# Convolution and softplus set step by step, and a new order of steps in a turn

## The chip, the cores and the metric

The kernel runs on one core of one Trainium2 chip. The metric is the device time of one execution in microseconds (us); lower is better.

## The reference

A transformer block with a state-space mixer and a gated feed-forward part, each behind a modulated layer norm, over 2 sequences of 2048 tokens with 512 channels. The part around the change is the mixer:

```python
zxbcdt = u @ W_in.T                                  # 512 -> z 1024, xBC 1280, dt 16
dt = softplus(dt_raw + dt_bias)
xBC = silu(conv(xBC, W_conv) + b_conv)               # 4 taps per channel, over time
x, Bm, Cm = xBC split into 1024, 128, 128
A = -exp(A_log)
Y, _ = _ssd(X, dt * A, Bm, Cm, CHUNK)                # scan over time in chunks, 16 heads of 64
y = (Y + Dp * X) * silu(z)
y = y * rsqrt(mean(y * y) + 1e-05) * norm_w
return y @ W_out.T
```

## The kernel before

The mixer goes over both sequences in 16 turns of 256 tokens, two chunks of 128 in each. A turn n projects its own tokens (z, dt, and ten tiles of xBC of 128 channels) and at the same time finishes the scan, the gate and the output projection of the turn before it, so that all engines work on two turns at once. Each engine has a fixed list of steps, and semaphores with counts join the lists. ScalarE copies a projected tile out of PSUM with the fourth tap and the bias; VectorE adds the three other taps in place, one instruction per tap, each waiting for the one before it; ScalarE applies silu. Softplus is a chain of 15 small instructions on VectorE, each of which needs the one before it. The feed-forward part follows after the last turn and has the rest of the span (from about 1000 us).

Of the kernel before, what the change touches and what calls it, by code (L numbers as in the profile page):

```python
# [12 lines left out]
P = 128  # L13
# [290 lines left out]
def mixer_stage(nc, T, A, ff, ctx):  # L304
# [30 lines left out]
    stats_step, normed, split, conv_step, softplus_step, sums_step = (  # L335
        sem(s) for s in ("stats_step", "normed", "split", "conv_step", "softplus_step", "sums_step"))
# [245 lines left out]
    def _(act):  # L582
# [39 lines left out]
        def silu_tile(n, b, m):  # L622

            wait(act, conv_step, n, 3 * MX, 3 * (m + 1))
            x = A.xc[b][:, m, :]
            nc.scalar.activation(x, x, ACT.Silu).then_inc(silu_done, 1)
# [127 lines left out]
        def turn(n, b):  # L754
            u = before(n)
            own, bef, nxt = has_own(n), has_before(n), has_next(n)
            if bef:
                evac_x(n, u, 0)
            if own:
                evac_zdt(n, b, 0)  # L760
                evac_zdt(n, b, 1)
                evac_tile(n, b, 0)
                evac_tile(n, b, 1)
                exp_dt(n)
            if bef:
                evac_B(n, u, 0)
            if own:
                evac_tile(n, b, 2)
                silu_q(n, b)
                evac_tile(n, b, 3)  # L770
                silu_tile(n, b, 0)
            if bef:
                evac_x(n, u, 1)
            if own:
                evac_tile(n, b, 4)
            if bef:
                evac_B(n, u, 1)
            if own:
                evac_tile(n, b, 5)
                widen_extra(n)  # L780
                silu_tile(n, b, 1)
                silu_tile(n, b, 2)
                silu_tile(n, b, 3)
                evac_tile(n, b, 6)
            if bef:
                square(u, 0)
                evac_g(n, u, 0)
            if own:
                evac_tile(n, b, 7)
                widen(n, 0)  # L790
                silu_tile(n, b, 4)
                evac_tile(n, b, 8)
            if bef:
                scale_out(n, u, 0)
            if own:
                evac_tile(n, b, 9)
                silu_z(n, 0)
                silu_tile(n, b, 5)
            if bef:
                square(u, 1)  # L800
                evac_g(n, u, 1)
            if own:
                silu_z(n, 1)
                silu_z(n, 2)
                silu_tile(n, b, 6)
                widen_second(n)
                silu_z(n, 3)
                silu_tile(n, b, 7)
            if nxt:
                evac_ln(after(n), 1 - b, n)  # L810
            if own:
                silu_tile(n, b, 8)
                silu_tile(n, b, 9)
                exp_decay(n, 0, 0)
                exp_decay(n, 0, 1)
            if bef:
                scale_out(n, u, 1)
            if own:
                exp_decay(n, 1, 0)
                exp_sums(n)  # L820
                exp_decay(n, 1, 1)
# [30 lines left out]
    def _(dve):  # L852
# [28 lines left out]
        def conv(n, b, m):  # L881

            a_wait(dve, a_emptied, n, ("m", m), 1)
            for j in range(3):
                if j:
                    wait(dve, conv_step, n, 3 * MX, 3 * m + j)
                nc.vector.scalar_tensor_tensor(A.xc[b][:, m, :], A.raw[:, m, j:j + SC], A.wconv[:, m, j:j + 1],  # L887
                                               A.xc[b][:, m, :], ALU.mult, ALU.add).then_inc(conv_step, 1)

        def tails(n, b):  # L890

            if n == N - 1:
                return
            wait(dve, conv_step, n, 3 * MX, 3 * MX)
            wait(dve, tail_step, n, 2, 0)
            nc.vector.tensor_copy(A.tail[b][:], A.raw[:, :, SC:SC + 3]).then_inc(tail_step, 1)
            nc.vector.tensor_copy(A.raw[:, :, 0:3], A.tail[1 - b][:]).then_inc(tail_step, 1)
# [15 lines left out]
        def softplus(n):  # L913


            wait(dve, edt_done, n, 1, 1)
            step = [2]

            def did(ins):
                ins.then_inc(softplus_step, 1)  # L920
                step[0] += 1

                wait(dve, softplus_step, n, SP_STEPS, step[0])

            did(nc.vector.tensor_scalar(sp2[:], sp1[:], 2.0, None, ALU.add))
            did(nc.vector.reciprocal(sp2[:], sp2[:]))
            did(nc.vector.tensor_tensor(sp3[:], sp1[:], sp2[:], ALU.mult))
            did(nc.vector.tensor_tensor(sp4[:], sp3[:], sp3[:], ALU.mult))
            did(nc.vector.tensor_scalar(sp5[:], sp4[:], 1.0 / 15.0, None, ALU.mult))
            for k in (13, 11, 9, 7, 5, 3):  # L930
                did(nc.vector.scalar_tensor_tensor(sp5[:], sp5[:], 1.0 / k, sp4[:], ALU.add, ALU.mult))
            did(nc.vector.scalar_tensor_tensor(sp5[:], sp5[:], 1.0, sp3[:], ALU.add, ALU.mult))
            did(nc.vector.tensor_scalar(sp0[:], sp0[:], 0.0, None, ALU.max))
            did(nc.vector.scalar_tensor_tensor(sp5[:], sp5[:], 2.0, sp0[:], ALU.mult, ALU.add))

            nc.vector.tensor_tensor(A.a[:], sp5[:], A.negA[:].unsqueeze(1).broadcast_to([P, NC, H]),
                                    ALU.mult).then_inc(softplus_step, 1)
# [142 lines left out]
        def first():  # L1080
# [3 lines left out]
            conv(n, b, 0)  # L1084
            conv(n, b, 1)
            conv(n, b, 2)
            softplus(n)
            measure_extra(n)
            conv(n, b, 3)
            setup.vector_turn0(dve, 0)  # L1090
            sums(n)
            conv(n, b, 4)
            conv(n, b, 5)
# [3 lines left out]
            conv(n, b, 6)  # L1097
            norm(after(n), n, 0)
            norm(after(n), n, 1)
            conv(n, b, 7)  # L1100
            conv(n, b, 8)
            conv(n, b, 9)
# [10 lines left out]
        def turn(n, b):  # L1113
            u = before(n)
            own, bef, nxt = has_own(n), has_before(n), has_next(n)
            if bef:
                mask_G(u)
                scores(u, 0, 0)
                scores(u, 0, 1)
                read_yoff(n, u, b, 0, 0)  # L1120
                scores(u, 1, 0)
                read_yoff(n, u, b, 0, 1)
                read_ydiag(u, 0, 0)
            if own:
                conv(n, b, 0)
                dt_first(n, b)
                conv(n, b, 1)
            if bef:
                read_ydiag(u, 0, 1)
                decay_X(n, u, 0)  # L1130
                gate(n, u, b, 0)
                read_state(u, b, 0, 0)
            if own:
                conv(n, b, 2)
            if bef:
                read_state(u, b, 0, 1)
            if own:
                conv(n, b, 3)
                softplus(n)
            if bef:  # L1140
                scores(u, 1, 1)
                low_g(n, u, 0)
            if nxt:
                stats(after(n), 0)
            if bef:
                read_yoff(n, u, b, 1, 0)
            if nxt:
                stats(after(n), 1)
            if own:
                measure_extra(n)  # L1150
                sums(n)
                conv(n, b, 4)
                conv(n, b, 5)
                conv(n, b, 6)
                conv(n, b, 7)
            if bef:
                read_ydiag(u, 1, 0)
            measure(n, 0)
            if bef:
                read_yoff(n, u, b, 1, 1)  # L1160
                read_ydiag(u, 1, 1)
                decay_X(n, u, 1)
                gate(n, u, b, 1)
            if nxt:
                norm(after(n), n, 0)
            if own:
                conv(n, b, 8)
            if bef:
                low_g(n, u, 1)
            if nxt:  # L1170
                norm(after(n), n, 1)
            if bef:
                read_state(u, b, 1, 0)
            if own:
                diff(n, 0, 0)
                conv(n, b, 9)
                diff(n, 0, 1)
                diff(n, 1, 0)
                measure_second(n)
            if nxt:  # L1180
                split_h(after(n), n, 0)
            if own:
                tails(n, b)
            if nxt:
                split_h(after(n), n, 1)
            if own:
                diff(n, 1, 1)
# [50 lines left out]
    def _(pe):  # L1238
# [190 lines left out]
        def turn(n, b):  # L1429
            u = before(n)  # L1430
            own, bef, nxt = has_own(n), has_before(n), has_next(n)
            if bef:
                scores_G(n, u, b)
            if own:
                project_zdt(n, 0)
            if bef:
                y_off(u, b, 0, 0)
            if own:
                project_zdt(n, 1)
            if bef:  # L1440
                transpose_x(n, u, b, 0)
                y_off(u, b, 0, 1)
# [3 lines left out]
            if bef:  # L1446
                y_diag(n, u, 0, 0)
# [16 lines left out]
            if bef:  # L1464
                transpose_B(n, u, b, 1)
                y_off(u, b, 1, 0)
# [4 lines left out]
            if own:  # L1471
                project_tile(n, 7)
            if bef:
                y_diag(n, u, 1, 0)
            if own:
                cumulate(n)
                project_tile(n, 8)
            if bef:
                project_out(n, u, 0)
            if own:  # L1480
                project_tile(n, 9)
            if bef:
                y_off(u, b, 1, 1)
            if own:
                turn_flag(n)
            if bef:
                y_diag(n, u, 1, 1)
            if own:
                project_z(n, 0)
            if bef:  # L1490
                states(n, u, 1, 0)
            if own:
# [7 lines left out]
            if bef:  # L1500
                states(n, u, 1, 1)
            if own:
                project_z(n, 3)
            if bef:
                project_out(n, u, 1)

        def drain(project):
# [5 lines left out]
            wait(pe, split, N, 2 * NC, 2 * NC)  # L1513
            project(0, 0)
# [510 lines left out]
```

## Time and profile before

| what | before |
|---|---|
| time, median of 3 runs | 1528.4 us (1525.9 to 1530.46) |
| time of the profiled execution | 1528.36 us |
| its span, first to last instruction | 1526.6 us |
| TensorE matmul busy | 1476.9 us (97%) |
| VectorE busy | 1200.0 us (79%) |
| ScalarE busy | 615.5 us (40%) |
| GpSimd busy | 314.2 us (21%) |
| convolution steps on VectorE, line 887 | 480 instructions, 228.1 us, 484 ns each |
| mean granted TensorE clock | 0.990 |

A share of busy time is a mean over the span: VectorE is nearly full in the mixer and half idle in the feed-forward part. The rows further down give the start of an instruction, its duration and, in square brackets, how long its engine stood idle ahead of it and what ended that; "issue" is idle time for which the profile shows no releaser. Rows that stand for several instructions (x3) were merged. Starts are counted from the start of the span.

### The profile page before, as it was taken

Reading aid. Unit: us, or ns where it says so; the run is one execution under the profiler, and the core shown is the slowest. Engines: PE = TensorE matmul, PEld = TensorE weight load, DVE = VectorE, ACT = ScalarE, POOL = GpSimd, SP = SyncE. Lnnn points to the kernel's source line nnn. Section 1 sums busy time; section 2 is a strip of 40 time slices with the busy share of each in tenths; the row PEclk is TensorE's granted clock in tenths of the full one; section 3 lists DMA queues with packets and bytes.
Section 4 is the critical chain, followed back from the end, with each engine's and each line's share of the span. In section 5 each row is a group of like instructions: output and inputs, shape, how many; then the busy total and the mean of one; then the engine's idle time right before and its main releaser. Section 6 shows DMA issues by size and latency. Waiting matters only on the chain.

```text
span 1526.6 us, 23567 instructions
## 1 busy us (share of the span) xinstructions
PE 1476.9 (97%) x8460; PEld 1231.7 (81%) x8460; DVE 1200.0 (79%) x2586; ACT 615.5 (40%) x1222; POOL 314.2 (21%) x344
## 2 busy tenths in 40 slices
PE   4999999999999999999999999999999999999998
PEld 4988878878878878888788788778888888888887
DVE  4679999999999999999999999966665464554632
ACT  3435654654654555556546546522221121121210
POOL 1402222132123122222221221213101101111011
PEclk9779999999999999999999999999999999999999
DMA  7332132122222221221321221452202112012010
GB/s 251 131 104 84 43 125 85 42 96 79 76 98 77 91 84 62 106 84 49 132 84 42 100 82 70 144 188 91 70 7 76 44 39 84 14 70 83 0 56 29
DMA packets 61414, 124.87 MB, mean 82 GB/s; under 512 B 13296, under 2 KB 15984, under 8 KB 56816
## 3 DMA queue, kind: packets, MB, share of 16 engines
q1 hardware_dynamic: 61296, 123.33, 23.4%
q8 instruction: 70, 1.15, 0.3%
q14 instruction: 48, 0.39, 0.1%
HBM read 97.62 MB, written 25.69 MB: 81 GB/s over the span
## 4 chain that ended last, share of the span: by engine, by line
PE 87%; issue 5%; DVE 3%; DMA 1%; POOL 1%; SPq 1%; ACT 1%; POOLq 0%; DVEq 0%; ACTq 0%
PE bank L1257 27%; PE bank L1833 17%; PE bank L1863 8%; PE bank L1352 7%; PE bank L1401 7%; PE bank L1399 5%; PE bank L1342 4%; PE bank L1364 3%; PE bank L1379 2%; PE bank L1324 2%; PE bank L272 1%; PE bank L1247 1%; PE bank L1814 1%; SPq L110 1%; DMA conv_in<-W_inT 1%
## 5 line engine op out<-in xcount | busy, mean ns | idle before, releaser
L887 DVE SCALAR_TENSOR_TENSOR xBC<-conv_in,wconv,xBC 128x256 f32<-128x256 f32 x480 | 228.1, 484 | 12.7 <-ACT xBC L619 1.3
L1668 ACT ACTIVATE silu_gate<-bank,sgate 128x512 f32<-128x512 f32 (+1 forms) x99 | 63.5, 642 | 367.3 <-PE bank L1833 347.9
L1740 DVE SCALAR_TENSOR_TENSOR hidden<-bank,sup,silu_gate 128x512 f32<-128x512 f32 (+1 forms) x99 | 68.3, 690 | 125.3 <-PE bank L1833 124.1
L542 POOL TENSOR_TENSOR X_D<-X,Drow 128x1024 f32<-128x1024 f32 x32 | 70.7, 2209 | 360.7 <-ACT X_D L703 302.7
L1863 PE MATMUL bank<-W_down,hidden_high 128*128 128x512 f32 x374 | 138.9, 390 | 0.0
L1833 PE MATMUL bank<-ff_h_high,W_gate 128*128 128x512 f32 (+1 forms) x352 | 132.1, 379 | 0.0
L1833 PE MATMUL bank<-ff_h_high,W_up 128*128 128x512 f32 (+1 forms) x352 | 130.9, 376 | 0.4 <-DVE hidden L1740 0.4
L1833 PE MATMUL bank<-ff_h_low,W_gate 128*128 128x512 f32 (+1 forms) x352 | 130.9, 376 | 0.0
L1833 PE MATMUL bank<-ff_h_low,W_up 128*128 128x512 f32 (+1 forms) x352 | 130.9, 376 | 0.0
L1257 PE MATMUL bank<-h_high,W_in_high 128*128 128x256 f32 x640 | 130.3, 326 | 0.1
L1863 PE MATMUL bank<-W_down,hidden_low 128*128 128x512 f32 x330 | 128.4, 389 | 0.0
L1352 PEld LDWEIGHTS bank<-X,decay 128*128 128x128 f32 x1024 | 120.8, 192 | 8.0 <-issue 8.0
L1352 PE MATMUL bank<-X,decay 128*128 128x64 f32 x1024 | 121.4, 272 | 0.6 <-DVE X_D L1019 0.6
L1257 PEld LDWEIGHTS bank<-h_high,W_in_high 128*128 128x128 f32 x640 | 91.6, 191 | 36.8 <-issue 28.7
L1401 PE MATMUL bank<-W_out,gT 128*128 128x512 f32 x256 | 115.0, 592 | 0.0
L1257 PE MATMUL bank<-W_in_high,h_high 128*128 128x272 f32 (+2 forms) x384 | 100.9, 386 | 14.5 <-DVE W_in_low L192 13.4
L618 ACT ACTIVATE conv_in<-bank 128x256 f32<-128x256 f32 x160 | 61.5, 384 | 127.4 <-PE bank L1257 126.7
L959 DVE TENSOR_SCALAR decay<-decay,sums 128x128 f32<-128x128 f32 x512 | 104.4, 281 | 0.1
L1660 POOL TENSOR_TENSOR ff_x_resid<-ff_branch,ff_x_resid 128x512 f32<-128x512 f32 x32 | 41.3, 1292 | 298.2 <-DVE ff_branch L1771 292.7
L1257 PE MATMUL bank<-h_low,W_in_high 128*128 128x256 f32 x640 | 102.0, 281 | 0.0
L1257 PE MATMUL bank<-h_high,W_in_low 128*128 128x256 f32 x640 | 102.0, 281 | 0.0
L1771 DVE TENSOR_TENSOR ff_branch<-bank,gate_row 128x512 f32<-128x512 f32 x32 | 22.1, 690 | 100.7 <-PE bank L1863 100.7
(181 smaller groups left out, 3366.7 us busy)
## 6 DMA issues: line engine op xcount, KB each, us to landing
decay<-sums_scratch SPq DMA_DIRECT2D x32, 1024.0 KB, 5.2
wq_rows<-wqT SPq DMA_DIRECT2D x33, 256.0 KB, 4.5
widened_scratch<-wq_rows SPq DMA_DIRECT2D x33, 256.0 KB, 2.6
x_tile<-x SPq DMA_DIRECT2D x32, 256.0 KB, 3.2
x_resid<-x SPq DMA_DIRECT2D x32, 256.0 KB, 3.1
x_scratch<-x_resid SPq DMA_DIRECT2D x32, 256.0 KB, 2.0
ff_x_resid<-x_scratch SPq DMA_DIRECT2D x32, 256.0 KB, 4.4
out<-ff_x_resid SPq DMA_DIRECT2D x32, 256.0 KB, 2.0
```

Of the source, the lines that this page charges most:

```text
L542: nc.gpsimd.tensor_tensor(A.XD[:].rearrange("p (h d) -> p h d", h=H), A.X[:].rearrange("p (h d) -> p h d", h=H), A.Drow[:].unsqueeze(2).br ...
L618: nc.scalar.activation(A.raw[:, m, 3:3 + SC], ps[:, 0:SC], ACT.Copy)
L887: nc.vector.scalar_tensor_tensor(A.xc[b][:, m, :], A.raw[:, m, j:j + SC], A.wconv[:, m, j:j + 1], A.xc[b][:, m, :], ALU.mult, ALU.add).the ...
L959: last = nc.vector.tensor_scalar(A.L[c][:, h, :], A.L[c][:, h, :], A.s3[:, c * H + h:c * H + h + 1], 0.0, ALU.subtract, ALU.min)
L1257: mm = nc.tensor.matmul(out, lhs(wp, ap), rhs(wp, ap), start=(i == 0), stop=(i == last))
L1352: mm = nc.tensor.matmul(ydiag[:, h * HD:(h + 1) * HD], A.L[c][:, g, :], A.X[:, g * HD:(g + 1) * HD], start=True, stop=True)
L1399: nc.tensor.matmul(ps[:], gT[gp][:, k, :], Wo[wp][:, k, :], start=(k == 0 and i == 0), stop=False)
L1401: mm = nc.tensor.matmul(ps[:], A.gT[:, k, :], A.Wo[:, k, :], start=False, stop=(k == KI - KH - 1))
L1668: self.nc.scalar.activation(B.sg[m % 2][:, 0:size], self.gates[m % 2][:, 0:size], ACT.Silu, scale=self.T.sgate[:, m:m + 1]).then_inc(self. ...
L1740: nc.vector.scalar_tensor_tensor(hid, self.ups[m % 2][:, 0:size], self.T.sup[:, m:m + 1], B.sg[m % 2][:, 0:size], ALU.mult, ALU.mult).then ...
L1833: mm = nc.tensor.matmul(ps[:, 0:self.TURNS[t][2]], W[:, k, m * P:(m + 1) * P].bitcast(dt), self.h(t, a, k).bitcast(dt), start=(k == 0 and ...
L1863: mm = nc.tensor.matmul(self.downs[c % 2][:], self.hidden_tile(t, a, m)[:, s].bitcast(dt), B.Wd[:, m, :].bitcast(dt), start=(m == 0 and a ...
```

## The change

Convolution and softplus become functions of one step, so that the list of VectorE can place every step by itself. The semaphore that counted convolution steps becomes two, one for even and one for odd tiles. In turns 1 to 15 VectorE's list sets steps of two tiles, of softplus and of other work alternately; the first turn and the drain keep their order. The lists of ScalarE and TensorE in a turn are ordered anew as well, and the drain of TensorE has one more wait on a count. Which instructions there are, and on what sizes, stays as it was. The hunks that spell out the first turn and ScalarE's list, and the middle of softplus, are left out.

```diff
@@ -332,8 +332,9 @@
     yoff_done, ydiag_done, state_done = sem("yoff_done"), sem("ydiag_done"), sem("state_done")
     silu_done, siluq_done, e3_done, edt_done, decay_done, sq_done = (
         sem(s) for s in ("silu_done", "siluq_done", "e3_done", "edt_done", "decay_done", "sq_done"))
-    stats_step, normed, split, conv_step, softplus_step, sums_step = (
-        sem(s) for s in ("stats_step", "normed", "split", "conv_step", "softplus_step", "sums_step"))
+    stats_step, normed, split, softplus_step, sums_step = (
+        sem(s) for s in ("stats_step", "normed", "split", "softplus_step", "sums_step"))
+    conv_even, conv_odd = sem("conv_even"), sem("conv_odd")
     tail_step, diff_done, G_masked, M_done, Xdec_done = (
         sem(s) for s in ("tail_step", "diff_done", "G_masked", "M_done", "Xdec_done"))
     yoff_read, ydiag_read, S_step = sem("yoff_read"), sem("ydiag_read"), sem("S_step")
@@ -621,7 +622,7 @@
 
         def silu_tile(n, b, m):
 
-            wait(act, conv_step, n, 3 * MX, 3 * (m + 1))
+            wait(act, (conv_even, conv_odd)[m % 2], n, 3 * MX // 2, 3 * (m // 2 + 1))
             x = A.xc[b][:, m, :]
             nc.scalar.activation(x, x, ACT.Silu).then_inc(silu_done, 1)
 
...
@@ -878,20 +880,22 @@
             nc.vector.tensor_tensor(A.hTlo[:, :, s], h, A.hThi[:, :, s].bitcast(F32),
                                     ALU.subtract).then_inc(split, 1)
 
-        def conv(n, b, m):
-
-            a_wait(dve, a_emptied, n, ("m", m), 1)
-            for j in range(3):
-                if j:
-                    wait(dve, conv_step, n, 3 * MX, 3 * m + j)
-                nc.vector.scalar_tensor_tensor(A.xc[b][:, m, :], A.raw[:, m, j:j + SC], A.wconv[:, m, j:j + 1],
-                                               A.xc[b][:, m, :], ALU.mult, ALU.add).then_inc(conv_step, 1)
+        def conv(n, b, m, j):
+
+            done, q = (conv_even, conv_odd)[m % 2], 3 * (m // 2) + j
+            if j == 0:
+                a_wait(dve, a_emptied, n, ("m", m), 1)
+            else:
+                wait(dve, done, n, 3 * MX // 2, q)
+            nc.vector.scalar_tensor_tensor(A.xc[b][:, m, :], A.raw[:, m, j:j + SC], A.wconv[:, m, j:j + 1],
+                                           A.xc[b][:, m, :], ALU.mult, ALU.add).then_inc(done, 1)
 
         def tails(n, b):
 
             if n == N - 1:
                 return
-            wait(dve, conv_step, n, 3 * MX, 3 * MX)
+            wait(dve, conv_even, n, 3 * MX // 2, 3 * MX // 2)
+            wait(dve, conv_odd, n, 3 * MX // 2, 3 * MX // 2)
             wait(dve, tail_step, n, 2, 0)
             nc.vector.tensor_copy(A.tail[b][:], A.raw[:, :, SC:SC + 3]).then_inc(tail_step, 1)
             nc.vector.tensor_copy(A.raw[:, :, 0:3], A.tail[1 - b][:]).then_inc(tail_step, 1)
@@ -910,31 +914,33 @@
             nc.vector.scalar_tensor_tensor(sp1[:], sp0[:], -1.0, sp0[:], ALU.mult, ALU.min) \
                 .then_inc(softplus_step, 1)
 
-        def softplus(n):
-
-
-            wait(dve, edt_done, n, 1, 1)
-            step = [2]
-
-            def did(ins):
-                ins.then_inc(softplus_step, 1)
-                step[0] += 1
-
-                wait(dve, softplus_step, n, SP_STEPS, step[0])
-
-            did(nc.vector.tensor_scalar(sp2[:], sp1[:], 2.0, None, ALU.add))
-            did(nc.vector.reciprocal(sp2[:], sp2[:]))
-            did(nc.vector.tensor_tensor(sp3[:], sp1[:], sp2[:], ALU.mult))
-            did(nc.vector.tensor_tensor(sp4[:], sp3[:], sp3[:], ALU.mult))
-            did(nc.vector.tensor_scalar(sp5[:], sp4[:], 1.0 / 15.0, None, ALU.mult))
-            for k in (13, 11, 9, 7, 5, 3):
-                did(nc.vector.scalar_tensor_tensor(sp5[:], sp5[:], 1.0 / k, sp4[:], ALU.add, ALU.mult))
-            did(nc.vector.scalar_tensor_tensor(sp5[:], sp5[:], 1.0, sp3[:], ALU.add, ALU.mult))
-            did(nc.vector.tensor_scalar(sp0[:], sp0[:], 0.0, None, ALU.max))
-            did(nc.vector.scalar_tensor_tensor(sp5[:], sp5[:], 2.0, sp0[:], ALU.mult, ALU.add))
-
-            nc.vector.tensor_tensor(A.a[:], sp5[:], A.negA[:].unsqueeze(1).broadcast_to([P, NC, H]),
-                                    ALU.mult).then_inc(softplus_step, 1)
+        def softplus(n, s):
+
+            if s == 0:
+                wait(dve, edt_done, n, 1, 1)
+                ins = nc.vector.tensor_scalar(sp2[:], sp1[:], 2.0, None, ALU.add)
+            else:
+                wait(dve, softplus_step, n, SP_STEPS, s + 2)
...
+                                              ALU.mult)
+            ins.then_inc(softplus_step, 1)
 
         def sums(n):
 
@@ -1118,73 +1158,115 @@
                 scores(u, 0, 0)
                 scores(u, 0, 1)
                 read_yoff(n, u, b, 0, 0)
+                read_ydiag(u, 0, 0)
                 scores(u, 1, 0)
                 read_yoff(n, u, b, 0, 1)
-                read_ydiag(u, 0, 0)
-            if own:
-                conv(n, b, 0)
+            if own:
                 dt_first(n, b)
-                conv(n, b, 1)
+                conv(n, b, 0, 0)
+                conv(n, b, 1, 0)
+                conv(n, b, 0, 1)
             if bef:
                 read_ydiag(u, 0, 1)
                 decay_X(n, u, 0)
                 gate(n, u, b, 0)
+            if own:
+                conv(n, b, 1, 1)
+            if bef:
                 read_state(u, b, 0, 0)
             if own:
-                conv(n, b, 2)
+                softplus(n, 0)
+                softplus(n, 1)
+                conv(n, b, 0, 2)
+                softplus(n, 2)
+                conv(n, b, 1, 2)
             if bef:
                 read_state(u, b, 0, 1)
             if own:
-                conv(n, b, 3)
-                softplus(n)
+                softplus(n, 3)
+                conv(n, b, 3, 0)
+                conv(n, b, 2, 0)
+                softplus(n, 4)
+                softplus(n, 5)
+                softplus(n, 6)
+                conv(n, b, 2, 1)
+                softplus(n, 7)
+            softplus(n, 8)
+            if own:
+                conv(n, b, 2, 2)
+                conv(n, b, 3, 1)
+            softplus(n, 9)
+            softplus(n, 10)
+            if own:
+                conv(n, b, 3, 2)
+            softplus(n, 11)
+            softplus(n, 12)
+            softplus(n, 13)
+            softplus(n, 14)
+            if own:
+                conv(n, b, 5, 0)
             if bef:
                 scores(u, 1, 1)
+            if own:
+                conv(n, b, 4, 0)
+            if bef:
                 low_g(n, u, 0)
             if nxt:
                 stats(after(n), 0)
+            if own:
+                measure_extra(n)
+                conv(n, b, 4, 1)
             if bef:
                 read_yoff(n, u, b, 1, 0)
+            if own:
+                conv(n, b, 4, 2)
+            if bef:
+                read_ydiag(u, 1, 0)
             if nxt:
                 stats(after(n), 1)
             if own:
-                measure_extra(n)
+                conv(n, b, 6, 0)
+                conv(n, b, 6, 1)
                 sums(n)
-                conv(n, b, 4)
-                conv(n, b, 5)
-                conv(n, b, 6)
-                conv(n, b, 7)
-            if bef:
-                read_ydiag(u, 1, 0)
-            measure(n, 0)
+                conv(n, b, 5, 1)
+                conv(n, b, 6, 2)
+                conv(n, b, 5, 2)
+            conv(n, b, 7, 0)
             if bef:
                 read_yoff(n, u, b, 1, 1)
                 read_ydiag(u, 1, 1)
-                decay_X(n, u, 1)
                 gate(n, u, b, 1)
             if nxt:
                 norm(after(n), n, 0)
-            if own:
-                conv(n, b, 8)
-            if bef:
+                norm(after(n), n, 1)
+            measure(n, 0)
+            if own:
+                conv(n, b, 8, 0)
+            conv(n, b, 7, 1)
+            if bef:
+                decay_X(n, u, 1)
                 low_g(n, u, 1)
-            if nxt:
-                norm(after(n), n, 1)
+            conv(n, b, 7, 2)
+            if own:
+                conv(n, b, 9, 0)
+                conv(n, b, 8, 1)
+                conv(n, b, 9, 1)
+                diff(n, 0, 0)
+                conv(n, b, 8, 2)
+                diff(n, 0, 1)
+                conv(n, b, 9, 2)
+                measure_second(n)
             if bef:
                 read_state(u, b, 1, 0)
             if own:
-                diff(n, 0, 0)
-                conv(n, b, 9)
-                diff(n, 0, 1)
                 diff(n, 1, 0)
-                measure_second(n)
             if nxt:
                 split_h(after(n), n, 0)
             if own:
                 tails(n, b)
+                diff(n, 1, 1)
             if nxt:
                 split_h(after(n), n, 1)
-            if own:
-                diff(n, 1, 1)
             if bef:
                 read_state(u, b, 1, 1)
 
@@ -1431,20 +1513,18 @@
             own, bef, nxt = has_own(n), has_before(n), has_next(n)
             if bef:
                 scores_G(n, u, b)
+                transpose_x(n, u, b, 0)
             if own:
                 project_zdt(n, 0)
-            if bef:
+                project_zdt(n, 1)
+            if bef:
+                y_diag(n, u, 0, 0)
                 y_off(u, b, 0, 0)
-            if own:
-                project_zdt(n, 1)
-            if bef:
-                transpose_x(n, u, b, 0)
+                transpose_B(n, u, b, 0)
+            if own:
+                project_tile(n, 0)
+            if bef:
                 y_off(u, b, 0, 1)
-                transpose_B(n, u, b, 0)
-            if own:
-                project_tile(n, 0)
-            if bef:
-                y_diag(n, u, 0, 0)
             if own:
                 project_tile(n, 1)
             if bef:
@@ -1462,34 +1542,25 @@
             if own:
                 project_tile(n, 5)
             if bef:
+                y_off(u, b, 1, 0)
                 transpose_B(n, u, b, 1)
-                y_off(u, b, 1, 0)
             if own:
                 project_tile(n, 6)
             if bef:
                 transpose_g(n, u, 0)
             if own:
                 project_tile(n, 7)
+                project_tile(n, 8)
+                cumulate(n)
             if bef:
                 y_diag(n, u, 1, 0)
-            if own:
-                cumulate(n)
-                project_tile(n, 8)
-            if bef:
                 project_out(n, u, 0)
+                y_off(u, b, 1, 1)
+                y_diag(n, u, 1, 1)
             if own:
                 project_tile(n, 9)
-            if bef:
-                y_off(u, b, 1, 1)
-            if own:
+                project_z(n, 0)
                 turn_flag(n)
-            if bef:
-                y_diag(n, u, 1, 1)
-            if own:
-                project_z(n, 0)
-            if bef:
-                states(n, u, 1, 0)
-            if own:
                 project_z(n, 1)
             if bef:
                 transpose_g(n, u, 1)
@@ -1498,11 +1569,12 @@
             if nxt:
                 transpose_ln(after(n), n)
             if bef:
+                states(n, u, 1, 0)
+            if own:
+                project_z(n, 3)
+            if bef:
+                project_out(n, u, 1)
                 states(n, u, 1, 1)
-            if own:
-                project_z(n, 3)
-            if bef:
-                project_out(n, u, 1)
 
         def drain(project):
 
@@ -1511,6 +1583,7 @@
             scores_G(n, u, b)
 
             wait(pe, split, N, 2 * NC, 2 * NC)
+            wait(pe, a_emptied, N, A_USES, -3)
             project(0, 0)
 
             wait(pe, a_emptied, N, A_USES, -2)
```

## Rows read from the trace of the kernel before

**Rows 1.** Busy us by engine in one 100 us stretch of the mixer, clock, DMA.

```profile
core 0: us, PE busy (x) PEld busy (x) DVE busy (x) ACT busy (x) POOL busy (x), PEclk, DMA share, GB/s
...
500.00:600.00 100.00, 97.95 (x625) 81.22 (x625) 97.08 (x226) 58.05 (x122) 20.83 (x19) 1.00 0.23 78
```

**Rows 2.** Timeline of TensorE: cumulation in two successive turns, and the idle time between.

```profile
602.53 0.36 PE L1306 MATMUL bank<-dtA,triu 128*128 128x32 f32 x2
...
639.68 1.10 PE L1342 MATMUL bank<-state,xBC 128*128 128x512 f32 x2 [1.04 <-issue]
...
661.82 0.36 PE L1306 MATMUL bank<-dtA,triu 128*128 128x32 f32 x2
```

**Rows 3.** Timeline of VectorE in the same turn.

```profile
638.90 0.68 DVE L1009 TENSOR_TENSOR y<-bank,exp_sums 128x512 f32<-128x512 f32 x1
...
646.14 0.19 DVE L906 TENSOR_TENSOR softplus<-z_dt,dt_bias 128x32 f32<-128x32 f32 x1
646.36 0.19 DVE L910 SCALAR_TENSOR_TENSOR softplus<-softplus 128x32 f32<-128x32 f32 x1
646.47 1.52 DVE L887 SCALAR_TENSOR_TENSOR xBC<-conv_in,wconv,xBC 128x256 f32<-128x256 f32 x3
```

More of the change, by code:

```diff
@@ L760, in turn @@
                 evac_zdt(n, b, 0)
+            if bef:
+                evac_B(n, u, 0)
+            if own:
                 evac_zdt(n, b, 1)
@@ L763, in turn @@
                 evac_tile(n, b, 1)
+                evac_tile(n, b, 2)
                 exp_dt(n)
-            if bef:
-                evac_B(n, u, 0)
-            if own:
-                evac_tile(n, b, 2)
+                evac_tile(n, b, 3)
                 silu_q(n, b)
-                evac_tile(n, b, 3)
                 silu_tile(n, b, 0)
+                evac_tile(n, b, 4)
             if bef:
                 evac_x(n, u, 1)
-            if own:
-                evac_tile(n, b, 4)
-            if bef:
                 evac_B(n, u, 1)
             if own:
+                silu_tile(n, b, 1)
                 evac_tile(n, b, 5)
[L780 to L783, printed above, removed]
                 evac_tile(n, b, 6)
@@ L786, in turn @@
                 square(u, 0)
+            if own:
+                widen_extra(n)
+                silu_tile(n, b, 2)
+            if bef:
                 evac_g(n, u, 0)
@@ L789, in turn @@
                 evac_tile(n, b, 7)
+                evac_tile(n, b, 8)
                 widen(n, 0)
+                silu_tile(n, b, 3)
                 silu_tile(n, b, 4)
-                evac_tile(n, b, 8)
             if bef:
@@ L797, in turn @@
                 silu_z(n, 0)
+            if bef:
+                evac_g(n, u, 1)
+            if own:
                 silu_tile(n, b, 5)
+                silu_tile(n, b, 6)
+                silu_z(n, 1)
+                widen_second(n)
+                silu_z(n, 2)
             if bef:
                 square(u, 1)
-                evac_g(n, u, 1)
-            if own:
[L803 to L808, printed above, removed]
             if nxt:
@@ L811, in turn @@
             if own:
+                silu_tile(n, b, 7)
                 silu_tile(n, b, 8)
                 silu_tile(n, b, 9)
+                silu_z(n, 3)
                 exp_decay(n, 0, 0)
@@ L819, in turn @@
                 exp_decay(n, 1, 0)
+                exp_decay(n, 1, 1)
                 exp_sums(n)
-                exp_decay(n, 1, 1)
         def drain():
@@ new lines, in softplus @@
+        def softplus(n, s):
[4 more added lines that the diff above has]
+                wait(dve, softplus_step, n, SP_STEPS, s + 2)
+            if s == 1:
+                ins = nc.vector.reciprocal(sp2[:], sp2[:])
+            elif s == 2:
+                ins = nc.vector.tensor_tensor(sp3[:], sp1[:], sp2[:], ALU.mult)
+            elif s == 3:
+                ins = nc.vector.tensor_tensor(sp4[:], sp3[:], sp3[:], ALU.mult)
+            elif s == 4:
+                ins = nc.vector.tensor_scalar(sp5[:], sp4[:], 1.0 / 15.0, None, ALU.mult)
+            elif 5 <= s <= 10:
+                ins = nc.vector.scalar_tensor_tensor(sp5[:], sp5[:], 1.0 / (23 - 2 * s), sp4[:], ALU.add, ALU.mult)
+            elif s == 11:
+                ins = nc.vector.scalar_tensor_tensor(sp5[:], sp5[:], 1.0, sp3[:], ALU.add, ALU.mult)
+            elif s == 12:
+                ins = nc.vector.tensor_scalar(sp0[:], sp0[:], 0.0, None, ALU.max)
+            elif s == 13:
+                ins = nc.vector.scalar_tensor_tensor(sp5[:], sp5[:], 2.0, sp0[:], ALU.mult, ALU.add)
+            elif s == 14:
+                ins = nc.vector.tensor_tensor(A.a[:], sp5[:], A.negA[:].unsqueeze(1).broadcast_to([P, NC, H]),
+                                              ALU.mult)
+            ins.then_inc(softplus_step, 1)
@@ L1120, in turn @@
                 read_yoff(n, u, b, 0, 0)
+                read_ydiag(u, 0, 0)
                 scores(u, 1, 0)
                 read_yoff(n, u, b, 0, 1)
-                read_ydiag(u, 0, 0)
             if own:
-                conv(n, b, 0)
                 dt_first(n, b)
-                conv(n, b, 1)
+                conv(n, b, 0, 0)
+                conv(n, b, 1, 0)
+                conv(n, b, 0, 1)
             if bef:
@@ L1131, in turn @@
                 gate(n, u, b, 0)
+            if own:
+                conv(n, b, 1, 1)
+            if bef:
                 read_state(u, b, 0, 0)
             if own:
-                conv(n, b, 2)
+                softplus(n, 0)
+                softplus(n, 1)
+                conv(n, b, 0, 2)
+                softplus(n, 2)
+                conv(n, b, 1, 2)
             if bef:
@@ L1137, in turn @@
             if own:
-                conv(n, b, 3)
-                softplus(n)
+                softplus(n, 3)
+                conv(n, b, 3, 0)
+                conv(n, b, 2, 0)
+                softplus(n, 4)
+                softplus(n, 5)
+                softplus(n, 6)
+                conv(n, b, 2, 1)
+                softplus(n, 7)
+            softplus(n, 8)
+            if own:
+                conv(n, b, 2, 2)
+                conv(n, b, 3, 1)
+            softplus(n, 9)
+            softplus(n, 10)
+            if own:
+                conv(n, b, 3, 2)
+            softplus(n, 11)
+            softplus(n, 12)
+            softplus(n, 13)
+            softplus(n, 14)
+            if own:
+                conv(n, b, 5, 0)
             if bef:
                 scores(u, 1, 1)
+            if own:
+                conv(n, b, 4, 0)
+            if bef:
                 low_g(n, u, 0)
@@ L1144, in turn @@
                 stats(after(n), 0)
+            if own:
+                measure_extra(n)
+                conv(n, b, 4, 1)
             if bef:
                 read_yoff(n, u, b, 1, 0)
+            if own:
+                conv(n, b, 4, 2)
+            if bef:
+                read_ydiag(u, 1, 0)
             if nxt:
@@ L1149, in turn @@
             if own:
-                measure_extra(n)
+                conv(n, b, 6, 0)
+                conv(n, b, 6, 1)
                 sums(n)
[L1152 to L1155, printed above, removed]
-            if bef:
-                read_ydiag(u, 1, 0)
-            measure(n, 0)
+                conv(n, b, 5, 1)
+                conv(n, b, 6, 2)
+                conv(n, b, 5, 2)
+            conv(n, b, 7, 0)
             if bef:
@@ L1165, in turn @@
                 norm(after(n), n, 0)
+                norm(after(n), n, 1)
+            measure(n, 0)
             if own:
-                conv(n, b, 8)
+                conv(n, b, 8, 0)
+            conv(n, b, 7, 1)
             if bef:
+                decay_X(n, u, 1)
                 low_g(n, u, 1)
-            if nxt:
-                norm(after(n), n, 1)
+            conv(n, b, 7, 2)
+            if own:
+                conv(n, b, 9, 0)
+                conv(n, b, 8, 1)
+                conv(n, b, 9, 1)
+                diff(n, 0, 0)
+                conv(n, b, 8, 2)
+                diff(n, 0, 1)
+                conv(n, b, 9, 2)
+                measure_second(n)
             if bef:
@@ L1174, in turn @@
             if own:
-                diff(n, 0, 0)
-                conv(n, b, 9)
-                diff(n, 0, 1)
                 diff(n, 1, 0)
-                measure_second(n)
             if nxt:
@@ L1433, in turn @@
                 scores_G(n, u, b)
+                transpose_x(n, u, b, 0)
             if own:
                 project_zdt(n, 0)
-            if bef:
-                y_off(u, b, 0, 0)
-            if own:
                 project_zdt(n, 1)
             if bef:
-                transpose_x(n, u, b, 0)
-                y_off(u, b, 0, 1)
+                y_diag(n, u, 0, 0)
+                y_off(u, b, 0, 0)
                 transpose_B(n, u, b, 0)
@@ L1446, in turn @@
             if bef:
-                y_diag(n, u, 0, 0)
+                y_off(u, b, 0, 1)
             if own:
@@ L1500, in turn @@
             if bef:
-                states(n, u, 1, 1)
+                states(n, u, 1, 0)
             if own:
@@ L1505, in turn @@
                 project_out(n, u, 1)
+                states(n, u, 1, 1)
         def drain(project):
```

## The prediction

> In the loop of sixteen turns TensorE and VectorE are both nearly full: in 100 us, 97.95 and 97.08 [rows 1]. A turn lasts 661.82 - 602.53 = 59.29 us [rows 2]. TensorE has one gap in it, 1.04 us ahead of an output-from-state product [rows 2]. The view names no releaser, but that product needs its bank read, and VectorE's read ends at 638.90 + 0.68 = 639.58, just before the product starts at 639.68 [rows 3]. So VectorE, which hardly waits, sets the period, and TensorE stands only about 1 us below it.
>
> What the change removes on VectorE: an independent instruction starts 0.08 us before its predecessor ends (646.36 + 0.19 against 646.47), while a dependent one starts 0.03 us after it (646.14 + 0.19 against 646.36) [rows 3]. So a dependent neighbour costs about 0.11 us. Twenty dependent steps of convolution and fourteen of softplus per turn have such a neighbour; alternation parts about nineteen and six of them. That is 25 x 0.11 = 2.8 us per turn taken from VectorE's work.
>
> Little of this reaches the end, because TensorE's products stay: 59.29 - 1.04 = 58.25 us per turn [rows 2]. Fifteen turns at 1.04 us are at most 16 us. The new order also moves both reads of the first chunk's off-diagonal product away from their producers, which should remove the gap itself, but it puts the last state product at TensorE's end of turn, where VectorE must now wait for it before masking; the first diagonal product comes earlier, too. I expect a fifth to a quarter of the gain to be lost in such waits: about 12.5 us gained, 1516 us. The feed-forward part keeps its time.
>
> The strongest way to the other side: VectorE, held at the end of a turn by the late state product, delivers the first masked scores late for the earlier diagonal product, and TensorE waits 1.5 us there in place of 1.04; with fifteen turns the time would be about 1535 us.
>
> I predict 1516 us, range 1509 to 1527; chances 0.72 faster by over 0.3%, 0.17 within 0.3%, 0.11 slower.

## The result and the profile after

The changed kernel is slower by half a per cent; the interval lies wholly above 1.

| what | before | after |
|---|---|---|
| time, median of 5 runs each | 1528.4 us | 1537.09 us (1534.12 to 1537.13) |
| ratio to before | | 1.0052, 95% interval 1.0036 to 1.0068 |
| time of the profiled execution, its span | 1528.36 us, 1526.6 us | 1534.12 us, 1532.4 us |
| TensorE matmul busy | 1476.9 us | 1484.5 us |
| VectorE busy | 1200.0 us | 1156.5 us |
| mean granted TensorE clock | 0.990 | 0.983 |

VectorE is busy for 43.5 us less, and the time still rises. The stretches of the mixer in the profile after, in the columns of [rows 1] (busy us by engine, granted clock, DMA):

```profile
core 0: us, PE busy (x) PEld busy (x) DVE busy (x) ACT busy (x) POOL busy (x), PEclk, DMA share, GB/s
...
500.00:600.00 100.00, 99.18 (x636) 82.44 (x635) 92.65 (x231) 58.72 (x123) 24.90 (x20) 1.00 0.22 79
600.00:700.00 100.00, 98.36 (x585) 79.38 (x583) 89.79 (x214) 51.95 (x106) 31.07 (x28) 0.98 0.24 85
...
604.00:607.80 3.80, 3.80 (x10) 2.98 (x11) 3.70 (x11) 1.70 (x5) 1.30 (x3) 0.55 0.02 4
```

VectorE falls from 97 to about 91 us in 100, TensorE stays at 98 to 99, and in the second stretch TensorE's granted clock is no longer full: in 3.8 us from 604.00 on it was 0.55 in the mean, so for most of them it stood at the lower of its two levels (1.2 of 2.4 GHz).

The timeline of TensorE in the profile after, which answers to [rows 2]: cumulation and first diagonal product of chunk 1, the first output projection, and the same a turn later.

```profile
600.38 0.30 PE L1388 MATMUL bank<-dtA,triu 128*128 128x32 f32 x2
...
601.17 2.00 PE L1434 MATMUL bank<-X,decay 128*128 128x64 f32 x16
603.99 0.51 PE L1481 MATMUL bank<-W_out_high,gT_high 128*128 128x512 f32 x1 [0.82 <-ACT xBC L620]
604.29 0.63 PE L1481 MATMUL bank<-W_out_high,gT_low 128*128 128x512 f32 x1
604.72 0.63 PE L1481 MATMUL bank<-W_out_low,gT_high 128*128 128x512 f32 x1
...
607.71 0.40 PE L1481 MATMUL bank<-W_out_high,gT_high 128*128 128x512 f32 x1
607.94 0.39 PE L1481 MATMUL bank<-W_out_high,gT_low 128*128 128x512 f32 x1
...
642.02 0.63 PE L1339 MATMUL bank<-h_high,W_in_low 128*128 128x256 f32 x4
642.49 1.02 PE L1424 MATMUL bank<-state,xBC 128*128 128x512 f32 x2
...
660.89 0.30 PE L1388 MATMUL bank<-dtA,triu 128*128 128x32 f32 x2
...
664.49 0.47 PE L1481 MATMUL bank<-W_out_high,gT_high 128*128 128x512 f32 x1 [0.82 <-ACT xBC L620]
664.81 0.40 PE L1481 MATMUL bank<-W_out_high,gT_low 128*128 128x512 f32 x1
...
719.85 0.30 PE L1388 MATMUL bank<-dtA,triu 128*128 128x32 f32 x2
```

Three things are to be seen. The old gap is gone: the output-from-state product at 642.49 starts without idle time, where [rows 2] had 1.04 us. A new gap of 0.82 us stands ahead of the first output projection, in this turn and the next (and in all fifteen). And behind that gap the products of the first turn start 0.43 us apart (604.29 to 604.72) instead of 0.23 (607.71 to 607.94): the clock has fallen to half for some 3.4 us (604.29 to 607.71). This is called a fall from here on. In the next turn it has not (0.40 us long at 664.81). So a turn with a fall lasts 660.89 - 600.38 = 60.51 us, one without 719.85 - 660.89 = 58.96 us, and a fall costs 1.55 us. The slow products stand in five turns (from 484.5, 604.0, 723.5, 842.9 and 962.4 us) and once in the drain, the work after the last turn that finishes the scan.

Who releases the gap is found by following its chain back through three more engines. The timelines of ScalarE, of VectorE and of GpSimd in the profile after, around the same 603 us:

```profile
598.98 0.60 ACT L674 ACTIVATE gT_high<-bank 128x512 fp32r<-128x512 f32 x1
602.51 0.60 ACT L679 ACTIVATE gT<-bank 128x512 f32<-128x512 f32 x1 [2.94 <-DVE gT_low L1051]
603.01 0.38 ACT L619 ACTIVATE conv_in<-bank 128x256 f32<-128x256 f32 x1
603.27 0.57 ACT L620 ACTIVATE xBC<-bank,bconv,wconv 128x256 f32<-128x256 f32 x1
```

```profile
599.67 2.13 DVE L890 SCALAR_TENSOR_TENSOR xBC<-conv_in,wconv,xBC 128x256 f32<-128x256 f32 x1
601.72 0.68 DVE L1051 TENSOR_TENSOR gT_low<-bank,gT_high 128x512 fp32r<-128x512 f32 x1
...
607.97 1.65 DVE L890 SCALAR_TENSOR_TENSOR xBC<-conv_in,wconv,xBC 128x256 f32<-128x256 f32 x4
612.89 0.69 DVE L1015 TENSOR_TENSOR y<-bank,exp_sums 128x512 f32<-128x512 f32 x1 [3.27 <-PE bank L1424]
...
645.52 0.19 DVE L914 SCALAR_TENSOR_TENSOR softplus<-softplus 128x32 f32<-128x32 f32 x1
645.63 1.27 DVE L890 SCALAR_TENSOR_TENSOR xBC<-conv_in,wconv,xBC 128x256 f32<-128x256 f32 x3
```

```profile
598.92 2.59 POOL L543 TENSOR_TENSOR X_D<-X,Drow 128x1024 f32<-128x1024 f32 x1 [18.45 <-ACT X_D L704]
```

TensorE waits for the PSUM bank that ScalarE empties in the step from 603.27 on; ScalarE had stood 2.94 us ahead of its second gate copy, for VectorE's low part of the gate (line 1051); and VectorE takes that step only at 601.72, because a convolution step of tile 4 ahead of it lasted 2.13 us. That step began while GpSimd's product ran and ended 0.29 us after it (601.80 against 598.92 + 2.59 = 601.51), and so it does in all fifteen turns; the four undisturbed steps at 607.97 took 1.65 us together. The last two rows of VectorE answer to [rows 3]: three steps now take 1.27 us where they took 1.52, so the alternation does what it should on VectorE. The 3.27 us at 612.89 are a wait for TensorE, and such waits are where the savings end up: ahead of this kind of step VectorE now stands 59.4 us in all between 100 and 960 us, where it stood 3.6 us before.

The spans of the two profiled executions differ by 5.8 us. The last cumulation is at 958.35 us before and at 958.78 us after. Four falls ahead of it cost 4 x 1.55 = 6.2 us, so without them the loop would be 5.8 us shorter than before. Behind it lie two more falls (3.1 us, if the one in the drain costs as much as those in the turns), the last turn's gap, and a 1.10 us wait of the flag's transpose for VectorE's last measurement, which the new order takes later. Without its six falls (9.3 us) the profiled execution would have ended at about 1523 us, under the 1526.6 us of before; that is an estimate from these rows.

### The profile page after: what moved, and what is told of

It reads as the page before. It is cut to its first block, busy times and chain, and to the rows that moved or that the text cites. A ratio compares the mean times of both kernels' runs of the same rounds, so it can differ in the third digit from the quotient of the medians.

```text
span 1532.4 us, 23583 instructions
## 1 busy us (share of the span) xinstructions
PE 1484.5 (97%) x8460; PEld 1237.7 (81%) x8460; DVE 1156.5 (75%) x2586; ACT 616.3 (40%) x1222; POOL 335.6 (22%) x344
## 4 chain that ended last, share of the span: by engine, by line
PE 79%; DVE 9%; issue 7%; DMA 1%; ACT 1%; POOL 1%; SPq 1%; POOLq 0%; ACTq 0%; DVEq 0%
PE bank L1339 21%; PE bank L1906 17%; PE bank L1936 8%; PE bank L1483 7%; PE bank L1481 6%; PE bank L1434 5%; PE bank L1446 4%; DVE xBC L890 3%; PE bank L1424 3%; PE bank L1406 2%; PE bank L272 1%; DVE decay L982 1%; DVE softplus L933 1%; PE bank L1461 1%; PE bank L1329 1%
## 5 line engine op out<-in xcount | busy, mean ns | idle before, releaser
L890 DVE SCALAR_TENSOR_TENSOR xBC<-conv_in,wconv,xBC 128x256 f32<-128x256 f32 x480 | 239.2, 527 | 2.6 <-ACT xBC L620 1.3
L543 POOL TENSOR_TENSOR X_D<-X,Drow 128x1024 f32<-128x1024 f32 x32 | 85.3, 2665 | 335.3 <-ACT X_D L704 298.7
L1339 PE MATMUL bank<-h_high,W_in_high 128*128 128x256 f32 x640 | 127.1, 321 | 0.0
L1339 PE MATMUL bank<-W_in_high,h_high 128*128 128x272 f32 (+2 forms) x384 | 87.7, 351 | 14.2 <-DVE W_in_low L192 13.3
```

The costliest lines, as they stand in the source:

```text
L543: nc.gpsimd.tensor_tensor(A.XD[:].rearrange("p (h d) -> p h d", h=H), A.X[:].rearrange("p (h d) -> p h d", h=H), A.Drow[:].unsqueeze(2).br ...
L1339: mm = nc.tensor.matmul(out, lhs(wp, ap), rhs(wp, ap), start=(i == 0), stop=(i == last))
```

## The experiments

Kernels of this section ran on one chip, beside 15 runs of the kernel before with a median of 1526.29 us.

### The low part of the gate ahead of the convolution step

```diff
+            if bef:
+                low_g(n, u, 0)
             if own:
                 conv(n, b, 4, 0)
-            if bef:
-                low_g(n, u, 0)
             if nxt:
                 stats(after(n), 0)
```

> The changed kernel with one step moved in VectorE's list: the low part of the first gate transpose is taken ahead of the first convolution step of tile 4, which stood 2.13 us while GpSimd's product ran. Theory: the 0.82 us wait of TensorE ahead of the first output projection hangs on that step, and the wait is what lets the granted clock fall to half in some turns (six times in the profiled execution, about 1.55 us each). Then wait and falls are both gone in the loop: 15 x 0.82 = 12 us and about 9 us less, 1512 to 1517 us. Rival 1: the clock falls because thin work (cumulation and diagonal product, side by side) stands there, whatever the wait; then the falls stay and the time is about 1524 us. Rival 2: VectorE's or ScalarE's next late step opens another wait of the same size; then 1528 to 1537 us.

Measured: 1509.69 us (1509.3 to 1511.62), ratio to before 0.9889, interval 0.9868 to 0.991. A stretch of busy time, the timeline of TensorE and that of VectorE of this kernel, in the columns used above:

```profile
700.00:800.00 100.00, 100.00 (x614) 81.63 (x613) 94.01 (x237) 57.67 (x119) 29.45 (x28) 1.00 0.25 85
```

```profile
706.71 0.30 PE L1388 MATMUL bank<-dtA,triu 128*128 128x32 f32 x2
...
707.50 2.00 PE L1434 MATMUL bank<-X,decay 128*128 128x64 f32 x16
709.30 0.48 PE L1481 MATMUL bank<-W_out_high,gT_high 128*128 128x512 f32 x1
709.62 0.40 PE L1481 MATMUL bank<-W_out_high,gT_low 128*128 128x512 f32 x1
...
764.67 0.30 PE L1388 MATMUL bank<-dtA,triu 128*128 128x32 f32 x2
```

```profile
706.45 0.69 DVE L1051 TENSOR_TENSOR gT_low<-bank,gT_high 128x512 fp32r<-128x512 f32 x1 [0.38 <-ACT gT_high L674]
707.06 1.05 DVE L890 SCALAR_TENSOR_TENSOR xBC<-conv_in,wconv,xBC 128x256 f32<-128x256 f32 x1
```

The gap is gone, TensorE is busy without a break, the clock stays full, and a turn lasts 764.67 - 706.71 = 57.96 us. From the diagonal product to the output projection it is 709.30 - 707.50 = 1.80 us, against 603.99 - 601.17 = 2.82 us in the changed kernel: the wait shown as 0.82 us cost 1.02. That is also why the time lies under the 1512 to 1517 us expected, which counted 0.82 us a turn: 15 x 1.02 = 15.3 us and six falls of 1.55 us make 24.6 us, and the two ratios to before (1.0052 and 0.9889) lie 24.9 us apart. The thin work (products of few columns: cumulation and diagonal product, side by side) is still there, and the clock falls in none of the fifteen turns; the mean clock was 0.989 to 0.991 in all four runs. So rival 1, by which the falls stay whatever the wait, is out. Rival 2 is out too: TensorE has no wait left in the loop. The convolution step behind the low part of the gate still takes 1.05 us (at 707.06), but TensorE does not wait for anything behind it.

### The cumulation apart from the diagonal product

```diff
                 project_tile(n, 7)
+                cumulate(n)
                 project_tile(n, 8)
-                cumulate(n)
             if bef:
                 y_diag(n, u, 1, 0)
```

> The changed kernel with one step moved in TensorE's list: the cumulation goes ahead of the projection of tile 8, so that this projection stands between it and the diagonal product. The wait of about 0.82 us ahead of the first output projection should stay. Theory that the clock falls where thin work and the wait adjoin: less thin work lies next to the wait, the falls of the clock go in the loop and the time is about 1526 us (9 to 12 us under the changed kernel). Rival: the wait alone lets the clock fall, then six or more falls stay and the time is 1534 to 1537 us. If the falls stay out and yet the time does not move, the falls were not the cause of the loss.

Measured: 1524.75 us (1522.42 to 1527.31), ratio 0.9978, interval 0.9965 to 0.9991. The timeline of TensorE and a stretch of busy time of this kernel:

```profile
596.51 0.30 PE L1388 MATMUL bank<-dtA,triu 128*128 128x32 f32 x2
...
597.30 0.74 PE L1339 MATMUL bank<-h_high,W_in_high 128*128 128x256 f32 x4
...
598.81 1.89 PE L1434 MATMUL bank<-X,decay 128*128 128x64 f32 x16
601.51 0.47 PE L1481 MATMUL bank<-W_out_high,gT_high 128*128 128x512 f32 x1 [0.80 <-ACT xBC L620]
601.82 0.39 PE L1481 MATMUL bank<-W_out_high,gT_low 128*128 128x512 f32 x1
```

```profile
600.00:700.00 100.00, 98.39 (x594) 79.59 (x594) 91.16 (x218) 53.58 (x111) 28.69 (x26) 1.00 0.28 95
```

The gap is there in every turn as in the changed kernel (0.80 us), and no turn of the loop has the slow products; one fall is left, in the drain. All turns but two last 58.9 to 59.0 us, like the turns of the changed kernel that have no fall, so that moving the cumulation took away the falls and little else. The granted clock was 0.989 to 0.992 in all ten runs, against 0.981 to 0.983 in those of the changed kernel. So in the turns of these kernels the clock fell only where the wait stood right behind all of the thin work, and the falls decide the sign: without them the change is 0.2% faster than before, with them 0.5% slower. Not each such turn has a fall (five of the fifteen in the changed kernel), and what picks these turns stays open.

### The alternation alone

The order of turn and the lists of ScalarE and TensorE are those of before; on VectorE only:

```diff
-                conv(n, b, 4)
-                conv(n, b, 5)
-                conv(n, b, 6)
-                conv(n, b, 7)
+                for m in (4, 6):
+                    for j in range(3):
+                        conv(n, b, m, j)
+                        conv(n, b, m + 1, j)
```

and in the same way tiles 0 with 1, 2 with 3 and softplus; tiles 8 and 9 keep three steps in a row.

> The kernel before with one part of the change alone: convolution and softplus step by step, with even and odd tiles counted apart, and steps of tiles 0 and 1, 2 and 3 (with softplus between), 4 and 5, 6 and 7 set alternately; the order of all else on VectorE, and the lists of ScalarE and TensorE, stay those of before. About 21 dependent neighbours are parted, by the rows of before 2.3 us of VectorE's turn. Theory of the prediction: VectorE set the period, the wait of 1.04 us ahead of the second output-from-state product closes, and the time is about 1513 us. Rival: the old order of the lists pins that wait (VectorE's read comes too late whatever VectorE saves), and the time stays at 1524 to 1530 us. In neither case does the clock fall in the loop, since no new wait stands beside thin work; if it falls, time is lost as in the changed kernel.

Measured: 1533.42 us (1532.15 to 1535.77), ratio 1.0044, interval 1.0031 to 1.0058; the clock stays full in the loop. The timelines of VectorE and of TensorE in this kernel:

```profile
667.84 4.82 DVE L889 SCALAR_TENSOR_TENSOR xBC<-conv_in,wconv,xBC 128x256 f32<-128x256 f32 x12
...
676.16 0.69 DVE L1014 TENSOR_TENSOR y<-bank,exp_sums 128x512 f32<-128x512 f32 x1 [2.12 <-PE bank L1398]
...
701.46 0.68 DVE L1014 TENSOR_TENSOR y<-bank,exp_sums 128x512 f32<-128x512 f32 x1
...
708.98 2.07 DVE L889 SCALAR_TENSOR_TENSOR xBC<-conv_in,wconv,xBC 128x256 f32<-128x256 f32 x5 [0.91 <-ACT xBC L620]
...
711.57 1.21 DVE L999 TENSOR_TENSOR X<-X,exp_sums 128x1024 f32<-128x1024 f32 x1
```

```profile
702.24 1.10 PE L1398 MATMUL bank<-state,xBC 128*128 128x512 f32 x2 [1.04 <-issue]
...
712.07 0.63 PE L1313 MATMUL bank<-h_high,W_in_low 128*128 128x256 f32 x4
712.84 1.12 PE L1420 MATMUL bank<-X,B_rows 128*128 128x512 f32 x2
```

Twelve steps take 4.82 us (5.81 before, in the row below), so that each of the eight neighbours parted there is worth 0.12 us. The gap ahead of the output-from-state product is 1.04 us as in [rows 2]. The saved time turns into waiting: VectorE stands 2.12 us at 676.16 for a product of TensorE. From there to TensorE's next such product VectorE works almost without a break. The twelve steps of before, and the busy time of that stretch before and in this kernel:

```profile
605.62 5.81 DVE L887 SCALAR_TENSOR_TENSOR xBC<-conv_in,wconv,xBC 128x256 f32<-128x256 f32 x12
```

```profile
613.60:639.68 26.08, 25.04 (x143) 19.84 (x141) 25.71 (x63) 15.43 (x29) 5.74 (x6) 1.00 0.23 85
```

```profile
676.16:702.24 26.08, 25.05 (x142) 19.84 (x141) 25.70 (x63) 15.43 (x29) 5.73 (x6) 1.00 0.22 85
```

The stretch lasts 26.08 us in both. It is the half of VectorE's turn from the read of chunk 1's output to the read of chunk 0's in the next turn, and the steps parted here lie outside of it. Behind the stretch TensorE works without a gap up to the product that VectorE reads at its next start. So a turn is this stretch and TensorE's share behind it, 26.08 + 33.21 = 59.29 us before, and what VectorE saves elsewhere cannot shorten it. The theory tested here, that every saving of VectorE shortens the turn, is out. The rival's mechanism holds, as the wait stayed; its time (1524 to 1530 us) does not, as the kernel took 1533.42. Its turns last 724.80 - 665.10 = 59.70 us (from cumulation to cumulation), 0.41 us more than before. Most of that comes from the order chosen here: a step of tile 1 now waits 0.91 us for ScalarE (708.98), the decay of X behind it ends at 712.78, and the state product starts at 712.84, 0.77 us behind the start of the rows ahead of it, where the same rows of before lie 0.47 us apart (649.48 and 649.95). That is 0.30 of the 0.41 us; the rest is not traced.

## Why the prediction was wrong

The forecast was 1516 us, faster by 12.5 us; measured were 1537.09 us against 1528.4. The main cause of the measured outcome is a new wait of TensorE ahead of the first output projection, shown as 0.82 us in each of fifteen turns and worth 1.02, and with it the fall of TensorE's granted clock to half for 3.4 us (in five turns and once behind them in the profiled execution, 1.55 us for each fall in a turn). With VectorE's low part of the gate moved ahead of one convolution step, the wait and the falls in the turns were both gone and the kernel took 1509.69 us, beside 1526.29 us for the kernel before on the same chip. With the wait left and only the cumulation moved away from the diagonal product, the falls in the turns were gone and the kernel took 1524.75 us. So the wait eats the gain, and the falls turn what is left into a loss: 16.6 us gained (1526.29 - 1509.69), 15 x 1.02 = 15.3 us lost to the wait, and six falls of 1.55 us, 9.3 us with the one behind the turns counted alike, give 1528.4 - 16.6 + 15.3 + 9.3 = 1536.4 us.

Point by point:

- The forecast had a dependent neighbour on VectorE cost about 0.11 us. That was right: in the old order of turn with the alternation alone, twelve convolution steps took 4.82 us instead of 5.81, 0.12 us for each of eight neighbours parted. It had alternation take some 2.8 us from VectorE's turn, and VectorE's busy time did fall by 43.5 us over fifteen turns, 2.9 us each. That the two agree is in part luck. The convolution steps themselves rose from 228.1 to 239.2 us, since one in each turn now meets GpSimd's product, and the multiplication of the state by its decay fell from 73.3 to 49.9 us, since in the turns it no longer meets that product. In VectorE's timeline of the kernel before, one such multiplication took 2.35 us beside the product, and the next one 0.68 us:

```profile
639.50 2.35 DVE L1013 TENSOR_TENSOR state<-state,exp_sums 128x512 f32<-128x512 f32 x1
...
643.51 0.68 DVE L1013 TENSOR_TENSOR state<-state,exp_sums 128x512 f32<-128x512 f32 x1
```

- The forecast had TensorE's gap of 1.04 us ahead of an output-from-state product go, and it went: the product starts without idle time after the change. Two reasons were given. The first, "VectorE, which hardly waits, sets the period", took a full engine for one whose every saved microsecond counts. With the alternation alone, in the old order, the gap stayed at 1.04 us and the kernel took 1533.42 us. Only VectorE's work between two meetings with TensorE counted, a stretch of 26.08 us with and without that alternation; savings elsewhere became a wait of 2.12 us. The second reason, that the new order moves VectorE's reads of the first chunk's product away from their producers, fits the runs but is not shown by itself: no run has the new order without the alternation, and the alternation alone left the convolution steps inside that stretch (tiles 8 and 9) as they were. Parting their four neighbours would save about 4 x 0.12 = 0.5 us by these rows, an estimate, which is half of the gap.
- The forecast bounded the gain by TensorE's own work, 58.25 us a turn, at about 16 us. That nearly held: with the wait removed the gain was 16.6 us, and a turn lasted 57.96 us instead of 59.29, so the new order also took 0.29 us from TensorE's own part.
- The step that failed in the sum was "a fifth to a quarter of the gain to be lost in such waits", some 3 to 4 us. The waits lost 15.3 us: nearly the whole gap came back elsewhere, 1.02 us per turn between the diagonal product and the output projection. The places named for such waits were the wrong ones. For the late state product VectorE stood 0.2 us a turn (3.2 us in fifteen), and the first diagonal product, which was to wait for the first masked scores, started without idle time. What was not followed was the diff's line that puts a convolution step of tile 4 ahead of the low part of the gate: there GpSimd's product runs, and the step lasted 2.13 us instead of under 0.5. The rival of a time near 1535 us was close to the measured one, but by another wait than the one it named.
- The clock was not in the forecast at all. The profile before shows the full clock in the loop (1.00 in each 100 us from 200 us on) with a gap of 1.04 us in each turn, and the forecast counted waits at their length alone; the falls added about 9 us to them.

On the slow step: the Trainium skill, in "SBUF — State Buffer", section "Who interferes with whom", states that a VectorE instruction with two inputs from SBUF contends with a GpSimd instruction that reads SBUF, and that one with at most one such input, outside of the two-port modes, does not. The trace agrees: the convolution step (two inputs from SBUF) ended 0.29 us after GpSimd's product, while the low part of the gate, one input of which is a PSUM bank, took 0.69 us beside the same product in the kernel with the two steps exchanged.

## What to carry to other kernels

A busy share near one does not make an engine the bound: look for the points where it meets the other engines, and count only the savings between the meeting that starts a wait and the one that ends it. Put a step that another engine waits for ahead of steps that GpSimd can hold up; a new order can move such a meeting with GpSimd to a step that something waits for. In TensorE's list, try to keep products of few columns apart from places where it may have to wait. When a trace after a change shows a lower mean clock, look for a short wait beside such products: here closing the wait gave back both.

## What was not expected of the hardware

In five of the fifteen turns of the changed kernel the granted clock fell to half for 3.4 us right behind a wait of 0.82 us that followed 32-column cumulations and 64-column diagonal products in a row. It did not fall in the turns where the same wait (0.80 us) stood behind a projection and then the diagonal products, nor where the thin products stood without the wait, nor in the turns of the kernel before, with a gap of 1.04 us behind eight transposes. The Trainium skill, in "TensorE: Matmul & The Clock Gate", section "Part 1: The HAM clock gate (the "warmup" mystery)", states that a gate lets through all or half of a 2.4 GHz clock by how busy TensorE has been of late; the rows agree on the two levels, with 512-column products 0.43 and 0.23 us apart.

What lies ahead of a wait is not all that decides. With the same gap in each turn, the clock fell in every second turn from 484.5 us on and in none earlier. And in the drain a wait of 1.41 us behind four transposes stands in all of these kernels, but in the profiled executions a fall came behind it only in the changed kernel and in the one with the cumulation moved, and none in the kernel before. What picks the turns, the runs do not show.
